# Latent attention: the value products of two steps as one block

## What was changed

In the first 13 chunks (26 steps) the value products of both steps of a chunk are issued in one block, in the odd round in which those of its second step stood before, and one ScalarE copy of 512 columns takes both halves of the bank. The last three chunks go step by step as before. The turned probabilities get a second buffer, chosen by the parity of the step; for the room, one weight remainder (`shared_lo`) moves to another place in SBUF. The counts that the waits use follow.

```diff
+JOINED = CHUNKS - 3
...
+def attended_by(s):
+
+    return s // 2 + 1 if s < 2 * JOINED else JOINED + s - 2 * JOINED + 1
...
-        l_pT = work[:, 6656:7680].rearrange("p (j l t) -> p j l t", j=2, l=TB)
+        l_pT = work[:, 6656:8704].rearrange("p (n j l t) -> p n j l t", n=2, j=2, l=TB)
...
-                nc.scalar.copy(l_pT[:, j], LT[j]).then_inc(lt_ok, 1)
+                nc.scalar.copy(l_pT[:, s % 2, j], LT[j]).then_inc(lt_ok, 1)
+
+            def chunk_attended(n):
+
+                p, c = chunk(n)
+                act.wait_ge(lv_mm, n + 1)
+                nc.scalar.copy(l_cT[:, p, 2 * S * c:2 * S * c + 2 * S], LC[:, :, :].rearrange("p n t -> p (n t)")).then_inc(lc_ok, 1)
...
-                if s >= 2:
+                if s >= 3 and s % 2 and (s - 3) // 2 < JOINED:
+                    chunk_attended((s - 3) // 2)
+                if s - 2 >= 2 * JOINED:
                     attended(s - 2)
...
-            def step_values(s):
+            def value_products(s):
 
                 b = step(s)[1]
-                pe.wait_ge(lt_ok, 2 * s + 2)
-                if s >= 2:
-                    pe.wait_ge(lc_ok, s - 1)
                 for l in range(TB):
                     for j in range(2):
-                        ins = mm(LC[XC * j:XC * j + XC, s % 2, :], lat[:, TB * b + l, :], l_pT[:, j, l, :],
+                        ins = mm(LC[XC * j:XC * j + XC, s % 2, :], lat[:, TB * b + l, :], l_pT[:, s % 2, j, l, :],
                                  start=(l == 0), stop=(l == TB - 1))
-                ins.then_inc(lv_mm, 1)
+                return ins
+
+            def chunk_values(n):
+
+                pe.wait_ge(lt_ok, 4 * n + 4)
+                if n:
+                    pe.wait_ge(lc_ok, n)
+                value_products(2 * n)
+                value_products(2 * n + 1).then_inc(lv_mm, 1)
+
+            def step_values(s):
+
+                pe.wait_ge(lt_ok, 2 * s + 2)
+                pe.wait_ge(lc_ok, attended_by(s - 2))
+                value_products(s).then_inc(lv_mm, 1)
...
                 if s < STEPS:
                     step_scores(s)
-                if s >= 2:
+                if s >= 3 and s % 2 and (s - 3) // 2 < JOINED:
+                    chunk_values((s - 3) // 2)
+                if s - 2 >= 2 * JOINED:
                     step_values(s - 2)
                 if 1 <= s <= STEPS:
                     step_turn(s - 1, 0)
```

More of the change, by code:

```diff
@@ L242, in decoder @@
             UE_hi = passing(at_end, "UE_hi", [P, KT, E6, 2, I6], F32R)
-            passing(at_end, "l_places", [P, 3584])
-            shared_lo = passing(at_end, "shared_lo", [P, SF, D], F32R)
         work = sb("work", [P, 9216])
@@ L294, in decoder @@
         lat = sb("lat", [P, NT, XC])
+        with ExitStack() as late:
+            shared_lo = passing(late, "shared_lo", [P, SF, D], F32R)
         latT = sb("latT", [P, T])
@@ L1681, in turned @@
                 act.wait_ge(lt_mm, 2 * s + j + 1)
-                nc.scalar.copy(l_pT[:, j], LT[j]).then_inc(lt_ok, 1)
+                nc.scalar.copy(l_pT[:, s % 2, j], LT[j]).then_inc(lt_ok, 1)
[3 more added lines that the diff above has]
+                nc.scalar.copy(l_cT[:, p, 2 * S * c:2 * S * c + 2 * S], LC[:, :, :].rearrange("p n t -> p (n t)")).then_inc(lc_ok, 1)
             def attended(s):
                 p, b = step(s)
-                act.wait_ge(lv_mm, s + 1)
+                act.wait_ge(lv_mm, attended_by(s))
                 nc.scalar.copy(l_cT[:, p, b * S:b * S + S], LC[:, s % 2, :]).then_inc(lc_ok, 1)
@@ L2274, in step_turn @@
                 ins.then_inc(lt_mm, 1)
-            def step_values(s):
+            def value_products(s):
                 b = step(s)[1]
-                pe.wait_ge(lt_ok, 2 * s + 2)
-                if s >= 2:
-                    pe.wait_ge(lc_ok, s - 1)
                 for l in range(TB):
                     for j in range(2):
-                        ins = mm(LC[XC * j:XC * j + XC, s % 2, :], lat[:, TB * b + l, :], l_pT[:, j, l, :],
+                        ins = mm(LC[XC * j:XC * j + XC, s % 2, :], lat[:, TB * b + l, :], l_pT[:, s % 2, j, l, :],
                                  start=(l == 0), stop=(l == TB - 1))
-                ins.then_inc(lv_mm, 1)
+                return ins
[9 more added lines that the diff above has]
+                value_products(s).then_inc(lv_mm, 1)
             def latent_out(t):
-                pe.wait_ge(lc_ok, (27, 28, 31, 32)[t // TB])
+                pe.wait_ge(lc_ok, attended_by((STEPS - 6, STEPS - 5, STEPS - 2, STEPS - 1)[t // TB]))
                 if t >= 2:
```

## The computation

```python
def _L1_xattn_ref(hidden_q, kv_c, Wq, w_kc_q, w_kc_kv, W_qr, W_kr, Wo):
    q_hk = (hidden_q @ Wq.T).reshape(Bv, Sv, H, K)
    q_big = jnp.einsum('bshk,hkq->bshq', q_hk, w_kc_q)
    ...
    q_big = _apply_rope(q_big, sin_q[None, :, None, :], cos_q[None, :, None, :])
    kv_r = _apply_rope(kv_c, sin_k[None], cos_k[None])
    q_r = jnp.einsum('bshq,hqr->bhsr', q_big, W_qr)
    k_r = jnp.einsum('bld,hdr->bhlr', kv_r, W_kr)
    scores = jnp.einsum('bhsr,bhlr->bhsl', q_r, k_r)
    attn = jax.nn.softmax(scores, axis=-1)
    ctx_c = jnp.einsum('bhsl,bld->bhsd', attn, kv_r)
    ctx_lat = jnp.einsum('bhsd,hkd->bhsk', ctx_c, w_kc_kv)
    ctx = ctx_lat.transpose(0, 2, 1, 3).reshape(Bv, Sv, H * K)
    return ctx @ Wo.T
```

## Baseline

| what | value |
|---|---|
| median time of 3 runs | 966.05 us |
| the profiled execution, its time and its span | 963.29 us, 961.3 us |
| busy: TensorE, VectorE, ScalarE, GpSimd | 908.1, 636.3, 497.9, 356.0 us |
| 660 to 680 us: busy TensorE, VectorE, ScalarE, GpSimd | 20.00, 13.11, 13.40, 14.97 us |
| 740 to 760 us: the same | 20.00, 13.62, 12.51, 13.38 us |
| granted clock in these two stretches, as a share of full speed | 1.00, 1.00 |

### Its profile

How to read it: one execution, slowest core, us unless ns; L and a number is a source line. 1 busy time by engine, 2 the same in 40 slices (tenths; PEclk the granted TensorE clock), 3 DMA queues, 4 the chain that set the end, 5 groups by cost and what they waited for, 6 DMA issues and landing times.

```text
span 961.3 us, 17059 instructions
## 1 busy us (share of the span) xinstructions
PE 908.1 (94%) x5572; PEld 734.8 (76%) x5572; DVE 636.3 (66%) x1722; ACT 497.9 (52%) x1710; POOL 356.0 (37%) x285
## 2 busy tenths in 40 slices
PE   4999999999999899999799998799999999989998
PEld 3788888888888788788566665477777767779997
DVE  6678777787776345563266677577676663487887
ACT  3466656656665011233587784267666664533332
POOL 3432242332422001010365586476777754720000
PEclk9999999999999999999999999799999999999999
DMA  4301101111011400610000000000020110000000
GB/s 124 140 31 53 38 30 52 38 52 37 31 30 48 158 1 0 284 33 1 1 2 1 2 1 1 1 1 1 1 89 1 45 45 1 1 1 12 12 11 11
DMA packets 12279, 34.13 MB, mean 36 GB/s; under 512 B 2680, under 2 KB 7800, under 8 KB 11200
## 3 DMA queue, kind: packets, MB, share of 16 engines
q1 hardware_dynamic: 12224, 33.42, 10.0%
HBM read 32.36 MB, written 1.05 MB: 35 GB/s over the span
## 4 chain that ended last, share of the span: by engine, by line
PE 82%; DVE 8%; ACT 4%; POOL 3%; issue 2%; DMA 1%; SPq 1%; DVEq 0%; POOLq 0%; ACTq 0%
PE bank L1815 18%; PE bank L2310 7%; PE bank L2214 6%; PE bank L1928 6%; PE bank L2249 5%; PE bank L2390 3%; PE bank L2273 3%; PE bank L2284 3%; PE bank L2294 3%; PE bank L2262 3%; PE bank L1826 3%; PE bank L1850 3%; PE bank L1838 3%; POOL work L733 2%; PE bank L2049 2%
## 5 line engine op out<-in xcount | busy, mean ns | idle before, releaser
L690 POOL TENSOR_TENSOR norm<-norm,half 128x16 f32<-128x16 f32 x16 | 46.4, 2902 | 189.7 <-DVE norm L895 189.7
L1815 PE MATMUL bank<-W_hi,H_hi 128*128 128x512 f32 x256 | 111.4, 435 | 2.5 <-DVE work L943 1.4
L1815 PE MATMUL bank<-W_hi,H_lo 128*128 128x512 f32 x256 | 102.6, 401 | 0.0
L1815 PE MATMUL bank<-W_lo,H_hi 128*128 128x512 f32 x256 | 101.9, 398 | 0.0
L939 DVE TENSOR_TENSOR work<-bank,work 128x256 f32<-128x256 f32 x128 | 53.9, 421 | 54.8 <-ACT work L1448 48.6
L771 POOL TENSOR_TENSOR work<-work,l_rc 128x512 f32<-128x512 f32 x64 | 65.4, 1044 | 63.2 <-DVE l_rc L1219 63.2
L1448 ACT ACTIVATE work<-bank 128x128 f32<-128x128 f32 x128 | 35.5, 278 | 101.1 <-PE bank L1815 100.8
L1675 ACT ACTIVATE work<-bank,l_nm 128x256 f32<-128x256 f32 x128 | 59.0, 473 | 48.4 <-DVE l_nm L1213 48.0
L733 POOL TENSOR_TENSOR work<-work,a_rc 128x512 f32<-128x512 f32 x64 | 65.3, 1042 | 47.0 <-DVE a_rc L1152 46.6
L1426 ACT ACTIVATE sq_out<-work 128x128 f32<-128x128 f32 x256 | 76.0, 301 | 5.7 <-DVE work L940 5.7
L1213 DVE TENSOR_REDUCE l_nm<-bank 128x2 f32<-128x512 f32 x64 | 41.2, 686 | 46.6 <-PE bank L2262 46.6
(11 more groups left out here) (250 smaller groups left out, 2561.5 us busy)
## 6 DMA issues: line engine op xcount, KB each, us to landing
HN<-in_w_head SPq DMA_DIRECT2D x15, 512.0 KB, 3.2
work<-in_qkv_b SPq DMA_DIRECT2D x16, 192.0 KB, 3.1
o_w<-in_o_w SPq DMA_DIRECT2D x1, 2048.0 KB, 7.9
big<-in_wq SPq DMA_DIRECT2D x1, 2048.0 KB, 11.6
o_w<-in_wo_T SPq DMA_DIRECT2D x1, 2048.0 KB, 16.6
big<-in_e_gu SPq DMA_DIRECT2D x1, 2048.0 KB, 7.6
work<-in_wkc SPq DMA_DIRECT2D x1, 1536.0 KB, 7.7
big<-in_qr_T SPq DMA_DIRECT2D x1, 1536.0 KB, 6.3
```

Of the source, the lines that this page charges most:

```text
L690: nc.gpsimd.tensor_tensor(norm[:, 1, :], norm[:, 0, :], half[:, :], ALU.pow).then_inc(ss_pow, 1)
L1815: ins = mm(PJ[t % 3][:, :], x_part[:, k, cols], w_part[:, j, k, :], start=(k == 0 and m == 0), stop=(k == KT - 1 and m == 2))
```

## Measured

Run time stayed within half a per cent, down by 0.4%.

The changed kernel takes 960.52 us (median of 15 runs, 958.24 to 963.46), the kernel before 965.66 us (15 runs, 961.54 to 966.90). The ratio is 0.996, with a 95% interval from 0.9948 to 0.9972: faster by about 3.9 us (2.7 to 5.0 us). The two medians by themselves lie 5.1 us apart; the text goes by the ratio, which was estimated from the runs together with its interval. The profiled execution took 960.41 us with a span of 958.5 us. The measured time lies in the forecast range of 960.3 to 965.0 us, near its lower end; the forecast was 962.0 us.

The account below looks back on a forecast made before the run. TensorE's own stream was taken to bound the latent attention loop; 13 chunks each saving 0.33 us for entering and leaving the value block gave about 4.3 us, so 962.0 us was forecast, between 960.3 and 965.0.

Parts of the forecast that it names:

- The price of a visit: In TensorE's latent attention loop, one visit to the value products costs about 1.17 us, eight added products 0.80 to 0.85 us.
- entering and leaving: The rest of a value-block visit on TensorE, 0.32 to 0.37 us, paid once instead of twice in 13 chunks: about 4.3 us.
- ScalarE's copies: In the latent attention loop, the halved number of ScalarE copies saves nothing by itself.
- The slack: Even steps: GpSimd's first scaling is there at 679.91, the turn asks at about 680.6: 0.7 us, more once odd steps lengthen.
- The strongest way to the other side: GpSimd's scaling 1.2 us later in most chunks: each even step waits 0.5 us, kernel about 968.3 us; chance of slower 0.04.

## Afterwards

### Why the prediction was right

- **The main cause.** In the loop TensorE goes through rounds, two to a chunk, an even and an odd one, and each block of value products that it meets between its other matmuls is a visit. TensorE was busy throughout this stretch (in both kernels in all of the 100 us from 650 to 750 us), and the change takes 13 visits to the block of value products out of its stream. A visit costs 0.30 us beyond its products, and a chunk of the loop got shorter by 0.27 us on average, from 12.73 and 12.68 us in turn to 12.44 us. From the scores of the second round to those of the thirtieth the loop took 173.14 us before and 169.68 us after: 3.46 us less, about 13 x 0.27 us, against 2.7 to 5.0 us by the runs. With the first step's products put back into the even round and all else of the change kept, the kernel took 964.79 us, 0.9994 of the time before (0.9983 to 1.0006), and a chunk again 12.74 and 12.68 us in turn. That settles it: the gain is the adjacency.
- **The price of a visit was sized nearly right, a little too high.** The forecast took it from the starts of neighbouring records: 1.17 us for a visit, less 0.80 to 0.85 us for eight products, left 0.32 to 0.37 us for entering and leaving. In the changed kernel the eight added products lengthened the block by 1.95 - 1.08 = 0.87 us, which leaves 0.30 us. The forecast had spread the starts of eight records evenly over their span. They start in pairs, a pair every 0.22 us, so eight take 4 x 0.216 = 0.86 us. So 13 x 0.30 = 3.9 us were to be had of the 4.3 us forecast. What the loop shows is 3.5 us: in the kernel before every second chunk was 0.05 us shorter than the other, in the changed kernel all are alike, and why is open.
- **The median came out lower than forecast all the same, and no run puts that down to the change.** The changed kernel's runs lie between 958.24 and 963.46 us around 960.52 us. With the block joined and its result copied in two halves, a chunk took the same 12.44 us and the median was 962.21 us. No run shows a gain outside the loop.
- **ScalarE's copies are worth nothing that can be measured, as said.** With two copies per chunk put back, and the block kept joined, the kernel took 0.9959 of the time before (0.9941 to 0.9977), which cannot be told from the change itself.
- **It adds up by chunks.** With 7 chunks joined the ratio was 0.9979 (0.9968 to 0.9990): about 2.0 us, a little over half of the gain with 13.
- **The slack held, and was smaller than thought.** The forecast gave GpSimd's scaling 0.7 us before the turn (TensorE's transpose of the probabilities) that now comes straight behind the scores, and more once the odd step is longer. In the same round of the changed kernel the scalings begin at 680.06 us and take 1.03 us each, so the first ends at about 681.1 us, and the turn starts at 681.64 us: about 0.5 us. It did not grow, because GpSimd comes to these scalings at the end of a row of work without idle time that begins with the scaling of the even round before, 680.06 - 671.88 = 8.18 us earlier (678.89 - 670.68 = 8.21 us in the kernel before). So what counts is the length of the whole chunk, and that got shorter. In the twelve even rounds of this kind the slack was 0.5 to 2.7 us. Only at the start of the loop did the turn wait for the scaling, about 0.2 us once. The strongest way to the other side, a wait in most chunks, did not come.

The lines behind the last reading, from the changed kernel's timeline of GpSimd and TensorE and, below, of GpSimd in the kernel before:

```profile
671.88 2.04 POOL L777 TENSOR_TENSOR work<-work,l_rc 128x512 f32<-128x512 f32 x2 [4.34 <-DVE l_rc L1225]
...
680.06 2.06 POOL L777 TENSOR_TENSOR work<-work,l_rc 128x512 f32<-128x512 f32 x2
...
681.64 0.60 PE L2287 MATMUL bank<-ident,work 128*128 128x128 f32 x4
```

```profile
670.68 2.04 POOL L771 TENSOR_TENSOR work<-work,l_rc 128x512 f32<-128x512 f32 x2 [3.46 <-DVE l_rc L1219]
```

- **What the forecast did not explain.** It said "entering and leaving" and stopped there. With all value products on tiles of 128 columns, the pause on the way in (0.21 us from score to value, 0.12 us without) and the idle of the weight load on the way out (0.39 us) were both gone. So the price belongs to the change of the tile's width. The Trainium skill, "TensorEngine Tiling (Array Packing)", section "Key Properties", states that "Changing tiling mode (not just tile) drains the TensorE"; this case's traces agree in that a pause stands at both changes, and price it at 0.30 us for the way in and out together. A drain itself is no row of the trace.

### What to carry to other kernels

Where TensorE is busy throughout, look at the starts of neighbouring matmuls at each change of kind, not at their lengths: a record group that starts late there is time that grouping like with like may give back. A weight load with idle "issue" time ahead of it is a hint, and not a proof: in the changed kernel the loads of the projection on line 2263 show 0.24 us of it one after another, with no change of tile between them. Products on narrow weight tiles can be worth collecting into fewer, longer blocks (here 0.27 us per chunk), at the price of one more buffer for their inputs; check first that the engine that feeds what now moves forward has slack. Halving the copies of ScalarE, which was off the path, brought nothing here. And a trace should be read over several rounds: here two kinds of chunk followed each other, and one of them alone overstated the gain.

### What the runs showed of the hardware

- The way into and out of a block on 64-column tiles cost 0.30 us in this kernel. From score to turn, both on 128 columns, a change of operands cost next to nothing: in the changed kernel the turn follows the last score after 0.13 us, against 0.12 us from score to score.
- Products on 64-column tiles, issued in turn to the two halves of the array, ran side by side: two start within 0.01 us of each other and the next two 0.22 us later, where on 128-column tiles one product of the same 256 columns starts every 0.22 us. From the first start to the last end, sixteen took 1.95 us on narrow and 3.62 us on wide tiles.
